# Filling TensorE's waits in a scan: direct products of three tiles and small unread products in the gaps, a third PSUM bank, and earlier loads

### What does this kernel compute?

```python
p = x.reshape(B, 3, 28, 8, 28, 8).transpose(0, 2, 4, 1, 3, 5).reshape(B, 784, 192)     # B = 16
h = p @ W_embed + b_embed + sin_positional_encoding(784, 64)[None]
for i in range(3):                                   # graph layers on the edges given
    hw = h @ W_gcn[i]
    agg = hw * snorm
    agg = agg.at[:, dst].add(hw[:, src] * enorm)
    h = relu(agg + b_gcn[i])
h = h @ W_out + b_out

def _ssm_layer(h, A, B, C, D):                       # 4 of these, over 784 tokens
    def step(state, u):
        y = einsum('bnh,n->bh', state, C.mean(0)) + u @ D.T
        return einsum('nm,bmh->bnh', A, state) + (u @ B.T)[:, :, None], y
    _, ys = jax.lax.scan(step, state0, jnp.swapaxes(h, 0, 1))
    return layernorm(gelu(jnp.swapaxes(ys, 0, 1), approximate=False) + h)
h = h + attn(layernorm(h))        # W_in, the 4 layers, layernorm, W_out
h = h + ffn(layernorm(h))         # top half of the tokens by a router: gelu MLP 64 -> 256 -> 64
```

### What does the change do?

Four things are done. In each step but the first, the direct products of three tiles move from the step's own loop into the previous advance: one of a tile's four products in each of the first six gaps between the scan's pieces, six in the last. Behind them stand one to three products of the identity with itself, of 112x112, in bank 3, which nothing reads; they stand in step 0's advance too. The direct products use three banks (0, 1, 7) in place of two, and the token states move from bank 7 to free columns of bank 4. The tables TURN, FEED, PROJECT and EVICT, which say how transposes, taps, projections and evictions are spread over a step's seven units, are redrawn.

The graph layers of TensorE stand in one branch, in place of one for the adjacency, one for each of the first two layers and one for the last. The embedding's weights and the second pair of images are issued ahead of the position table and the parameters, eight parameter loads go to ScalarE's queue, and the graph's and the later weights are issued behind the fourth pair.

```diff
-TURN = [0, 0, 2, 3, 7, 7, 7, 7]
-FEED = [0, 0, 0, 0, 0, 9, 15, LC]
-PROJECT = [0, 0, 0, 0, 2, 4, 6, 7]
-EVICT = [0, 0, 2, 7, 7, 7, 7, 7]
+TURN = [0, 2, 2, 5, 6, 7, 7, 7]
+FEED = [0, 0, 0, 0, 0, 0, 15, LC]
+PROJECT = [0, 0, 0, 0, 0, 3, 5, 7]
+EVICT = [0, 0, 4, 7, 7, 7, 7, 7]
+EARLY = 3
+GAP = [1, 1, 1, 1, 1, 1, 6]
+IDLE = [1, 1, 1, 1, 1, 2, 3]
+DIRECT_BANK = [(0, 1, 7)[i % 3] for i in range(STEPS * NT - 3)] + [0, 1, 0]
...
             load_pair(0)
-            sp.wait_ge(zeroed, 1)
             for dst, src in emb_loads:
                 sp.dma_start(dst, src, allow_slow_non_contiguous=True).then_inc(emb_in, 16)
+            load_pair(1)
+            sp.wait_ge(zeroed, 1)
             for dst, src in pos_loads:
                 sp.dma_start(dst, src, allow_slow_non_contiguous=True).then_inc(pos_in, 16)
-            for dst, src in par_loads:
-                sp.dma_start(dst, src).then_inc(par_in, 16)
-            load_pair(1)
-            for dst, src in graph_loads:
-                sp.dma_start(dst, src).then_inc(graph_in, 16)
-            sp.wait_ge(zeroed, 2)
-            for dst, src in wts_loads:
-                sp.dma_start(dst, src, allow_slow_non_contiguous=True).then_inc(wts_in, 16)
+            for dst, src in par_loads[PAR_ACT:]:
+                sp.dma_start(dst, src).then_inc(par_in[0], 16)
             for g in range(2, NP):
                 permuted(sp, 2 * g - 4)
                 permuted(sp, 2 * g - 3)
                 load_pair(g)
+                if g == 3:
...
-            for l in range(NG - 1):
-                hidden(l)
-                with nc.tensor.If(other_graph > 0):
-                    aggregate(l, False, 0, NP)
-                with nc.tensor.Else():
-                    aggregate(l, True, 0, NP)
-            hidden(NG - 1)
+            def graph_layers(sparse):
+                for l in range(NG - 1):
+                    hidden(l)
+                    aggregate(l, sparse, 0, NP)
+                hidden(NG - 1)
+                last_aggregates(sparse)
+
             with nc.tensor.If(other_graph > 0):
-                last_aggregates(False)
+                adjacency()
+                graph_layers(False)
             with nc.tensor.Else():
-                last_aggregates(True)
+                graph_layers(True)
...
             def advance(s):
                 for r in range(1, LEVELS + 1):
                     scan(s, r)
-                    if s > 0 and r == 3:
-                        direct(s, 0)
+                    between(s, r - 1)
                 z_states(s)
+                between(s, LEVELS)
                 z_tokens(s)
-
-
-            def direct(s, k):
+                between(s, LEVELS + 1)
+
+
+            def between(s, i):
+                if s > 0:
+                    for j in range(sum(GAP[:i]), sum(GAP[:i + 1])):
+                        direct(s, j // HP, j % HP, j % HP + 1)
+                for _ in range(IDLE[i]):
+                    mm(PS[0:TT, 3, 0:TT], IDENT[0:TT, 0:TT], IDENT[0:TT, 0:TT], start=True, stop=True)
+
+            def direct(s, k, g0=0, g1=HP):
                 l, h = s // 2, s % 2
-                n = 2 * UNITS + s * NT + k
-                pe.wait_ge(tok_ev, n - 1)
-                token_major(n, h, k, SWD[:, l, :, :])
+                i = s * NT + k
+                before = direct_before(i)
+                if g0 == 0:
+                    pe.wait_ge(tok_ev, 2 * UNITS + (i - 1 if before is None else before + 1))
+                token_major(DIRECT_BANK[i], h, k, SWD[:, l, :, :], g0, g1)
...
                 for k in range(NT):
-                    if k > 0 or s == 0:
+                    if k >= EARLY or s == 0:
                         direct(s, k)
...
@@ scalar
+            for dst, src in par_loads[:PAR_ACT]:
+                act.dma_start(dst, src).then_inc(par_in[1], 16)
```

More of the change, by code:

```diff
@@ L48 @@
 HALVES = 2 * NP
+PAR_ACT = 8
 GH = GRID // 2
@@ L54, with direct_before @@
 ORDER = {(4, 1): (5, 0), (5, 0): (4, 1)}
-TURN = [0, 0, 2, 3, 7, 7, 7, 7]
-FEED = [0, 0, 0, 0, 0, 9, 15, LC]
-PROJECT = [0, 0, 0, 0, 2, 4, 6, 7]
-EVICT = [0, 0, 2, 7, 7, 7, 7, 7]
+TURN = [0, 2, 2, 5, 6, 7, 7, 7]
[6 more added lines that the diff above has]
+DIRECT_BANK = [(0, 1, 7)[i % 3] for i in range(STEPS * NT - 3)] + [0, 1, 0]
+def direct_before(i):
+    return max((j for j in range(i) if DIRECT_BANK[j] == DIRECT_BANK[i]), default=None)
 def tower(nc, x, w_embed, b_embed, w_gcn, b_gcn, w_tok, b_tok, edges, w_in, b_in, w_out, b_out,
@@ L168, in tower @@
         graph_in = sem("graph_in")
-        par_in = sem("par_in")
+        par_in = [sem("par_in0"), sem("par_in1")]
         wts_in = sem("wts_in")
@@ L359, in tower @@
                      for m, w, n in ((0, A, 1), (1, B, 2), (2, C, 1), (3, D, 2)) for a in range(n) for i, s in enumerate(halves)]
-        par_loads += [(WIO[:, j, 64 * a:64 * a + 64], w) for j, w in enumerate((w_in, w_out)) for a in range(2)]
+        par_loads = [(WIO[:, j, 64 * a:64 * a + 64], w) for j, w in enumerate((w_in, w_out)) for a in range(2)] + par_loads[::-1]
         wts_loads = []
@@ L453, in _ @@
                 load_pair(g)
+                if g == 3:
+                    for dst, src in graph_loads:
+                        sp.dma_start(dst, src).then_inc(graph_in, 16)
+                    sp.wait_ge(zeroed, 2)
+                    for dst, src in wts_loads:
+                        sp.dma_start(dst, src, allow_slow_non_contiguous=True).then_inc(wts_in, 16)
             for l in range(NL):
@@ L542, in _ @@
                 if e == 0:
-                    pe.wait_ge(par_in, 16 * len(par_loads))
+                    pe.wait_ge(par_in[0], 16 * (len(par_loads) - PAR_ACT))
+                    pe.wait_ge(par_in[1], 16 * PAR_ACT)
                     pe.wait_ge(zeroed, 2)
@@ L555, in _, with adjacency @@
             other_graph = nc.tensor.value_load(FLAG[0:1, 0:1], min_val=0, max_val=2 * NE)
-            with nc.tensor.If(other_graph > 0):
+            def adjacency():
                 pe.wait_ge(eye_set, 1)
@@ L614, in aggregate, with token_major @@
                     last.then_inc(agg_mm, 1)
-            def token_major(n, h, k, w):
-                for g in range(HP):
-                    last = mm(PS[0:TT, n % 2, 128 * g:128 * g + 128], UC[:, HP * h + g, TT * k:TT * k + TT],
+            def token_major(b, h, k, w, g0=0, g1=HP):
+                for g in range(g0, g1):
+                    last = mm(PS[0:TT, b, 128 * g:128 * g + 128], UC[:, HP * h + g, TT * k:TT * k + TT],
                               w, start=True, stop=True)
-                last.then_inc(tok_mm, 1)
+                if g1 == HP:
+                    last.then_inc(tok_mm, 1)
             def h1_units(h, k0, k1):
@@ L628, in h1_units @@
                         pe.wait_ge(tok_ev, n - 1)
-                    token_major(n, h, k, WL[:, 0, :])
+                    token_major(n % 2, h, k, WL[:, 0, :])
             def last_aggregates(sparse):
@@ L672, in win_units @@
                     pe.wait_ge(tok_ev, n - 1)
-                    token_major(n, h, k, WL[:, 1, :])
+                    token_major(n % 2, h, k, WL[:, 1, :])
             transposes(0, 0)
@@ L687, in taps @@
                         if s > 0:
-                            pe.wait_ge(z_ev, s)
+                            pe.wait_ge(zt_ev, s)
                     for a, rows in enumerate(halves):
@@ L719, in z_tokens @@
                 for c in range(4):
-                    last = mm(PS[0:TT, 7, 0:8 * NT], EJ[CH:TW, c, :], zv[:, c], start=(c == 0), stop=(c == 3))
+                    last = mm(PS[0:TT, 4, 2 * TT:2 * TT + 8 * NT], EJ[CH:TW, c, :], zv[:, c], start=(c == 0), stop=(c == 3))
                 last.then_inc(zt_mm, 1)
@@ L741, in project @@
                 pe.wait_ge(uc_ready, turned(5, h) + k + 1)
-                if w == 0:
-                    pe.wait_ge(zt_ev, STEPS)
+                if w == 1:
+                    pe.wait_ge(tok_ev, 2 * UNITS + 51)
                 if w >= 2:
@@ L922, in z_tokens @@
                 nc.scalar.copy(ZT[:, s % 2, :, :].rearrange("p k b -> p (k b)"),
-                               PS[0:TT, 7, 0:8 * NT]).then_inc(zt_ev, 1)
+                               PS[0:TT, 4, 2 * TT:2 * TT + 8 * NT]).then_inc(zt_ev, 1)
             def advance(s):
@@ L938, in gelu @@
                 for b in range(8):
-                    ins = nc.scalar.activation(GEL[:, n % 2, CH * b:CH * b + CH], PS[0:TT, n % 2, CH * b:CH * b + CH],
+                    ins = nc.scalar.activation(GEL[:, n % 2, CH * b:CH * b + CH], PS[0:TT, DIRECT_BANK[u], CH * b:CH * b + CH],
                                                ACT.Gelu, bias=ZT[:, s % 2, k, b:b + 1])
```

### Where does the old version spend its time?

The page is one execution under the profiler, slowest core; times in us unless marked ns, Lnnn a source line. Parts: engine busy times, 40 slices in busy tenths (PEclk is TensorE's granted clock), DMA queues, the critical chain, the costliest instruction groups (busy, mean ns, idle before and its releaser), DMA issues.

```text
span 699.6 us, 11715 instructions
## 1 busy us (share of the span) xinstructions
PE 559.3 (80%) x4401; PEld 468.9 (67%) x4401; DVE 462.2 (66%) x1477; ACT 279.9 (40%) x763; POOL 165.0 (24%) x143
## 2 busy tenths in 40 slices
PE   2388986898987398598888888889763967999986
PEld 2265655898986387487877778778663656756666
DVE  2156563464547968828788788785879959227676
ACT  3244330130301042347747658557653633513330
POOL 5011004000000400405334235243222310701155
PEclk9989898998999779589779789787996969999997
DMA  8863203200000000000020030000000000000017
GB/s 138 188 179 84 56 1 74 35 2 2 1 3 1 0 1 2 0 1 3 1 53 2 1 53 3 0 17 1 1 1 0 1 0 1 0 1 1 1 33 153
DMA packets 35624, 19.20 MB, mean 27 GB/s; under 512 B 33736, under 2 KB 34056, under 8 KB 35560
## 3 DMA queue, kind: packets, MB, share of 16 engines
q1 hardware_dynamic: 35272, 18.07, 11.7%
q0 software_dynamic: 288, 0.27, 0.6%
HBM read 11.45 MB, written 3.21 MB: 21 GB/s over the span
## 4 chain that ended last, share of the span: by engine, by line
PE 58%; DVE 21%; ACT 11%; issue 5%; SPq 2%; DMA 1%; DVEq 0%; ACTq 0%
PE PS L619 9%; PE PS L611 7%; PE PS L593 6%; PE PS L691 6%; PE PS L819 5%; ACT XTB L939 4%; PE PS L664 4%; ACT UC L895 4%; DVE POS L1274 4%; PE PS L809 3%; PE PS L702 3%; PE PS L516 3%; PE PS L528 3%; DVE BIG L1266 2%; PE PS L505 2%
## 5 line engine op out<-in xcount | busy, mean ns | idle before, releaser
L1274 DVE BATCH_NORM_STATS2 POS<-BIG 112x6 f32<-112x64 f32 x672 | 93.2, 211 | 42.0 <-POOL BIG L1102 41.0
L1102 POOL TENSOR_TENSOR BIG<-BIG,XTB 112x512 f32<-112x512 f32 x56 | 71.3, 1273 | 161.2 <-ACT XTB L939 161.2
L939 ACT ACTIVATE XTB<-PS,ZT 112x64 f32<-112x64 f32 x448 | 97.3, 350 | 13.7 <-PE PS L619 13.3
L664 PE MATMUL PS<-IDENT,BIG 112*128 112x112 f32 x392 | 66.8, 322 | 44.5 <-DVE BIG L1318 31.2
L664 PEld LDWEIGHTS PS<-IDENT,BIG 112*128 112x128 f32 x392 | 52.5, 176 | 55.9 <-DVE BIG L1318 36.7
L895 ACT COPY UC<-PS 128x448 f32<-128x448 f32 x98 | 60.8, 683 | 61.6 <-PE PS L664 61.6
L619 PE MATMUL PS<-SWD,UC 128*112 128x128 f32 x448 | 73.2, 315 | 0.2 <-ACT XTB L939 0.2
L619 PEld LDWEIGHTS PS<-SWD,UC 128*112 128x112 f32 x448 | 63.3, 208 | 4.2 <-ACT XTB L939 0.4
L884 ACT ACTIVATE UC<-XS,BIAS 128x784 f32<-128x784 f32 x24 | 22.6, 948 | 108.4 <-DVE XS L1239 108.4
L611 PE MATMUL PS<-BAND,BIG 112*128 112x168 f32 (+2 forms) x384 | 58.1, 319 | 7.6 <-issue 7.6
L611 PEld LDWEIGHTS PS<-BAND,BIG 112*128 112x128 f32 x384 | 57.3, 213 | 8.2 <-issue 8.1
(11 more groups left out here) (184 smaller groups left out, 842.4 us busy)
## 6 DMA issues: line engine op xcount, KB each, us to landing
XS<-in_x SPq DMA_DIRECT2D x16, 588.0 KB
XS<-R SPq DMA_DIRECT2D x8, 448.0 KB, 8.0
out<-BIG SPq DMA_DIRECT2D x14, 196.0 KB, 3.1
POS<-in_pos SPq DMA_DIRECT2D x1, 392.0 KB, 6.4
R<-in_L_ffn_w SPq DMA_DIRECT2D x4, 64.0 KB, 2.3
out<-BIG SPq DMA_DIRECT2D x2, 112.0 KB, 2.9
out<-BIG SPq DMA_DIRECT2D x2, 84.0 KB, 2.1
CM<-in_L_attn_Bm SPq DMA_DIRECT2D x4, 32.0 KB, 5.1
```

The lines of the kernel that those rows point to most:

```text
L664: last = nc.tensor.transpose(PS[:, b + n % 2, TT * g:TT * g + TT], T[:, k, 8 * h + 2 * g:8 * h + 2 * g + 2, :], IDENT[0:TT, 0:TT])
L939: ins = nc.scalar.activation(GEL[:, n % 2, CH * b:CH * b + CH], PS[0:TT, n % 2, CH * b:CH * b + CH], ACT.Gelu, bias=ZT[:, s % 2, k, b:b + 1])
L1102: g_.tensor_tensor(tv, tv, GEL[:, u % 2, :].rearrange("p (b c) -> p b c", b=8), ALU.add).then_inc(gel_used, 1)
L1274: ins = v_.bn_stats(ST[:, h, 8 * k + b, :], src[:, k, 8 * h + b, :])
```

### How fast was the old version?

| | before |
|---|---|
| median of 3 executions | 701.8 us (692.11 to 703.73) |
| profiled execution | 701.46 us, span 699.6 us |
| TensorE matmul busy | 559.3 us (80%) |
| TensorE weight load busy (overlaps) | 468.9 us (67%) |
| VectorE busy | 462.2 us (66%) |
| ScalarE busy | 279.9 us (40%) |
| GpSimd busy | 165.0 us (24%) |
| chain that ended last, by engine | PE 58%, DVE 21%, ACT 11%, issue 5%, SP queue 2% |
| mean granted clock of TensorE | 0.87 of full |

### What did the forecast say?

The prediction took the scan layers to be bound by a loop through TensorE and ScalarE. Gains of 24, 5.5 and 6 us, about 35 us, less 2 us at VectorE's tail, gave 33 us, thus 669 us, range 655 to 685 us.

### What happened to the run time?

Run time went down by 4.4%.

The changed kernel takes 666.33 us (median of 4 executions, 664.59 to 668.68), the kernel before 702.16 us (692.11 to 703.73); the ratio is 0.956, with a 95% interval of 0.944 to 0.969.

What follows compares the result with a forecast made beforehand.

Steps and rivals of the forecast that it cites:

- 24 us for the scan: Scan layers' loop through TensorE and ScalarE: some 3.5 us saved in each of seven steps, 24 us in all.
- 5.5 us for the one branch: Graph layers: the one branch takes out three issue gaps of about 1.9 us, 5.5 us.
- 6 us for the loads: Start: second pair of images, whose transfer held the chain for 8.9 us, issued some 10 us earlier; 6 us gained.
- 2 us lost at the end: VectorE's tail: 2 us lost from the sum of about 35 us, leaving 33 us.
- seven waits of 0.43 us would be filled: Advance: each level's gap work, one direct and one unread product of about 0.26 us each, lasts about as long as its wait.
- the clock would stay at full: Advance: clock stays at full instead of falling to 0.50; token states shrink from 1.74 to about 0.9 us.
- 3.2 us of advance: Advance in each step: 10.4 us down to about 7.2 us, losing a direct tile at 2.05 us and with shorter matmuls.
- 1 us behind it: Direct products and taps in each step: one tile fewer among the taps gives 1 us more.
- VectorE would not bind in the steps: Scan steps: VectorE, busy for 21 to 22 us a step, doesn't bind yet.
- The strongest way to end slower: Advance: clock falls despite fillers, each step grows by some 4 us, about 718 us; slower by over 2% had chance 0.03.

### Why was the prediction right, and in which steps it was not?

The prediction was 669 us, with 655 to 685 us; the kernel takes 666.33 us. That the time was met so closely is partly luck: of the sum's four terms (24 us for the scan, 5.5 us for the one branch, 6 us for the loads, 2 us lost at the end) the first was some 7 us too large and the second 6 to 10 us too small, and they cancelled.

**What makes the kernel faster.** Three parts add up. With the scan's part alone the kernel took 684.9 us and without any part 701.21 us: 16.3 us. With the one branch alone it took 689.76 us: 11.4 us (in its trace the stretch it acts on is 15.6 us shorter, in that of the whole change 13.7 us). With the new order of the loads alone it took 697.24 us against 703.26 us: 6.0 us, though those executions overlap. Together this is 33.7 us, beside the 35.8 us of the whole.

**The scan's loop was rightly named, and mis-sized: 24 us forecast, about 17 us measured** (1.5 and 15.6 us between the token states of the first advance and those of the last). A step, the work of one layer on half of the images, ends with an advance: five scan products, the states and the token states, each waiting for ScalarE's copy of the one before. The forecast was that these seven waits of 0.43 us would be filled, with one direct and one unread product each, that the clock would stay at full, and that a step would shrink by 3.5 us (its own pieces, 3.2 us of advance and 1 us behind it, make 4.2 us). The clock did stay: 0.50 before in the later part of the advance, 1.00 after, and the token states fell from 1.74 to 1.03 us. But a step shrank by 2.60 us, from 27.46 to 24.86: 1.0 us between the first scan product and the token states, 0.6 us in these, and 1.0 us in the rest, as was forecast for the tile moved out of it.

The advance is thus the piece that was mis-sized, for three reasons. First, the forecast took a gap's two products to last about as long as the wait. With both, a round of the scan lasts 1.07 to 1.11 us; with the direct one alone, at full clock, 0.99 us. Second, it let the full clock shorten the scan's own products, but the first of them had run at full clock before as well (0.55 us at either side); only what stood later in the advance could gain. Third, it took one of the longer advances for all of them. The one that it read fell from 10.3 us, between the end of the taps (the convolution products ahead of the scan) and that of the token states, to 8.1 us. But from the first scan product to the token states, the last six advances took 6.31 to 8.28 us before, 7.5 us on the average, and 6.55 us after: the shortest of before, all at full clock and with one direct tile (four direct products) in it, was shorter than those of the changed kernel. And in two of the six steps the clock still falls, now in the stretch where ScalarE evicts; a direct tile then takes up to 1.9 us in place of 1.04, and the step 26.0 us in place of 24.3.

**The unread products do less than their clock suggests.** These are the products whose results nothing reads. Without them the kernel took 664.55 us, and a step 24.99 us, though the clock fell in five of the last seven advances. They pay only where the gaps have nothing real in them: with them alone in the gaps a step took 25.88 us, 1.6 us less than before. The direct products alone give 2.5 of the 2.6 us a step: they take three tiles off the loop and put them where TensorE waits anyway. The prediction had given a good part of the gain to the clock. The redrawn tables and the third bank were always changed together with the direct products, so their share is not shown.

**The one branch was the term most off: 5.5 us forecast, 13.7 us in the trace.** The forecast took one gap of 1.9 us from the chain of waits and three of its like. The chain's piece is what was left of a gap behind VectorE's last work; TensorE itself stood for 2.72, 2.46 and 2.42 us. And what wasn't seen at all is the clock behind the gaps: the band products that followed (the graph's sums over neighbours) ran at a granted 0.91, 0.83 and 0.83 and took 48.6 us in place of 41.8. So 7.6 us of gaps and 6.8 us of slower products, 14.4 us in the layers, less 0.7 us elsewhere in the stretch. Part of what is lost there is 0.5 us in step 0's advance, where the unread products lengthen the rounds and nothing real fills them. The five kernels with one branch have neither gap nor dip at the band products; the three with the branches of before have all three gaps, and the dip behind eight of their nine. The Trainium skill (Runtime: NRT & Kernel Launch, Instruction fetch mechanics) states that a taken branch to a target outside the fetched window stalls the fetch of instructions. The gaps that the profile puts down to issue agree with that; no run here shows the fetch itself. The longest such gap is still there: ahead of the first graph product, where TensorE reads the value that decides the branch, and the branch stands, TensorE idles for 6.28 us before and 6.19 us after, and the products behind it take 16.3 and 16.2 us where the same number takes 13.8 us in the next layer.

**The loads: 6 us forecast, 4 to 6 us measured.** The second pair of images is copied 8.5 us earlier (17.3 us in place of 25.8), but the third only 4.2 us (30.9 in place of 35.1), while the DMA engines are busy for 0.73 to 0.82 of the first 40 us in both kernels. Half of what one transfer gains is lost at the next. The granted clock is lower as well: from 20 to 40 us it is 0.75 to 0.83 in the four kernels with the new loads and 0.96 to 1.00 in the four with the old. What each of the two costs no run shows.

**The loss of 2 us at VectorE's tail did not come.** The rest after the last token states takes 200.6 us in both.

**That VectorE would not bind in the steps holds only just.** In two of the last six steps of the changed kernel TensorE waits 1.38 us for VectorE ahead of its second group of transposes; in the others it waits as long for ScalarE. The chain that ended last runs through VectorE for 26% of the span, where it was 21%. That 24.3 us is not VectorE's floor is seen in the kernel without the unread products, where one step went from scan to scan in 425.43 - 401.92 = 23.5 us.

**The strongest way to end slower, a clock that falls in spite of the fillers, came about only in part** in the changed kernel: in step 0's advance, where the token states still take 1.74 us, and behind the advance in two steps, at 1.7 us each. Where it was made to fall in most advances, by leaving the unread products out, it cost nothing that could be measured.

### What carries over to other kernels?

A wait in a serial loop is best filled with work that has to be done anyhow, and with as much as fits: the piece that overhangs the wait is paid in every round. Products that nothing reads can hold the clock, but price them against the rounds that they lengthen; here they came out even. Before a forecast multiplies one round or one gap by its count, look at several of them: here the advances before differed by 2 us. When TensorE stands for a few microseconds between dense stretches, look at the granted clock behind the gap as well: here the gaps' price was near double their length (7.6 us of gaps, 6.8 us of slower products).

### What did the runs show of the hardware?

- A branch between dense stretches of matmuls cost TensorE 2.2 to 2.9 us of idle time each, nine times in three kernels. Behind eight of these nine gaps the granted clock was 0.83 to 0.91 over the next 10 to 20 us of products that kept it wholly busy, and the group took up to 19.95 us in place of 16.67. Ahead of the graph layers, where a value is read and a branch follows, all eight kernels idle for 6.1 to 6.6 us; no run takes the two apart.
- The Trainium skill (TensorE: Matmul & The Clock Gate, Part 1) states two levels, 2.4 GHz for a busy array and 1.2 GHz for an idle one. The traces agree in stretches that lie at one level: 0.50 in the later part of the advance before, 1.00 in that of the changed kernel, and the same token states at 1.74 and 1.03 us. Values such as 0.83 are means over a stretch with both: within the window that shows 0.91, the clock is 0.50 at first and 1.00 from 140 us on.
- A full clock that was bought with longer gaps did not shorten the steps: a kernel whose last seven advances had token states at 1.74 us in five and at 1.03 us in two gave the same mean step within 0.13 us as one with all seven at 1.02 to 1.04 us.
- Small products in the gaps did not hold the clock everywhere. With them and one direct tile in the advance the token states took 1.03 us; with them alone, in step 0's advance, they took 1.74 us in all four kernels that had them.
